# Eleven filler matmuls instead of seven ahead of the expert rows, in a fused attention and mixture-of-experts block

**Trace summary.** One profiled execution on the slowest core, in us unless ns is written; L12 is line 12 of the kernel. 1 busy time (PEld: TensorE's weight loads), 2 busy tenths in 40 slices (PEclk: granted clock), 3 DMA queues, 4 the chain that ended last, 5 costly groups with the idle time before them and its releaser, 6 DMA issues.

```text
span 305.8 us, 6484 instructions
## 1 busy us (share of the span) xinstructions
PE 268.6 (88%) x2173; PEld 127.9 (42%) x2173; DVE 228.0 (75%) x641; ACT 158.7 (52%) x300; POOL 130.0 (43%) x162
## 2 busy tenths in 40 slices
PE   8788998999979999879899998998885688999981
PEld 3433334334525444335344443423653533555541
DVE  7789898779868889998899989428775504666661
ACT  1230367457747557547667665654630017776650
POOL 2101946136766426642634125224075711555454
PEclk9999979999979999979999999999999799999998
DMA  6365337541383441327533311030011243333100
GB/s 224 115 207 156 100 113 232 146 134 52 101 266 120 105 137 56 94 96 234 159 97 95 96 57 55 0 108 0 2 70 69 103 148 98 92 104 103 43 12 0
DMA packets 29592, 32.10 MB, mean 105 GB/s; under 512 B 3720, under 2 KB 23310, under 8 KB 29548
## 3 DMA queue, kind: packets, MB, share of 16 engines
q1 hardware_dynamic: 28024, 28.53, 31.4%
q0 software_dynamic: 1536, 3.16, 3.0%
HBM read 18.67 MB, written 13.13 MB: 104 GB/s over the span
## 4 chain that ended last, share of the span: by engine, by line
PE 45%; DVE 25%; DMA 9%; issue 7%; POOL 5%; ACT 3%; SPq 3%; another core or an unknown queue 1%; POOLq 0%; DVEq 0%; ACTq 0%
DVE mxp L1010 9%; PE ot L624 7%; PE a L770 7%; PE b L540 5%; DMA qst<-m 5%; PE p L556 3%; POOL rows_scr L1549 2%; PE b L791 2%; PE a L514 2%; PE p L601 2%; PE b L781 2%; PE a L521 2%; SPq L426 2%; PE ot L791 1%; PE a L650 1%
## 5 line engine op out<-in xcount | busy, mean ns | idle before, releaser
L837 ACT ACTIVATE pt<-b 128x512 f32<-128x512 f32 x160 | 92.5, 596 | 59.6 <-PE b L540 57.5
L1493 POOL TENSOR_SCALAR_AFFINE_SELECT pt<-pt 128x512 f32<-128x512 f32 x64 | 40.2, 639 | 95.6 <-ACT pt L837 95.4
L1010 DVE TENSOR_REDUCE mxp<-a 128x4 f32<-128x512 f32 x107 | 72.2, 685 | 8.7 <-PE a L521 5.0
L540 PE MATMUL b<-qst,kst 54*128 54x256 bf16 (+3 forms) x256 | 61.5, 308 | 7.1 <-DMA qst<-m 5.3
L624 PE MATMUL ot<-pt,vaug 128*32 128x256 f32 (+3 forms) x512 | 49.1, 458 | 0.4 <-POOL pt L1493 0.4
L514 PE MATMUL a<-kst,qst 48*128 48x128 bf16 (+1 forms) x342 | 41.6, 236 | 3.7 <-DVE mxp L1010 2.9
L540 PEld LDWEIGHTS b<-qst,kst 54*128 54x128 bf16 x256 | 18.1, 95 | 61.1 <-ACT pt L837 32.7
L1010 DVE TENSOR_REDUCE mxp<-b 128x4 f32<-128x512 f32 x53 | 36.3, 685 | 4.5 <-PE b L514 2.4
L1556 POOL DMA_INDIRECT out<-pt x24 | 23.3, 971 | 32.7 <-DVE pt L1378 28.7
L514 PEld LDWEIGHTS a<-kst,qst 48*128 48x128 bf16 x342 | 19.8, 96 | 11.2 <-issue 5.7
L770 PE MATMUL a<-wgu_sb,pt 128*64 x48 | 22.8, 597 | 1.3 <-DVE pt L1392 1.3
(11 more groups left out here) (195 smaller groups left out, 477.3 us busy)
## 6 DMA issues: line engine op xcount, KB each, us to landing
wgu_sb<-in_w_gu SPq DMA_DIRECT2D x16, 256.0 KB, 3.1
rows_scr<-zrow SPq DMA_DIRECT2D x12, 257.0 KB, 3.7
pt<-rows_scr SPq DMA_DIRECT2D x24, 128.5 KB
qst<-q_scr SPq DMA_DIRECT2D x30, 96.0 KB, 3.1
kst<-k_scr SPq DMA_DIRECT2D x30, 96.0 KB, 3.2
wdn_sb<-in_w_dn SPq DMA_DIRECT2D x16, 128.0 KB, 3.3
q_scr<-parts SPq DMA_DIRECT2D x4, 384.0 KB, 2.6
k_scr<-parts SPq DMA_DIRECT2D x4, 384.0 KB, 3.6
```

What stands on the lines that cost most here:

```text
L540: mm = pe.matmul(to[:, col:col + KEY_WIDTH[kt]], kst[rows_z, slot_, kt * P:(kt + 1) * P], qst[rows_z, slot_, kt * P:S], start=True, stop=True,
L837: nc.scalar.activation(pt[:, u % 2, S * i:S * (i + 1)], b_ring[c % len(b_ring)][:, :], ACT.Exp, scale=SCALE).then_inc(b_read, 1)
L1010: nc.vector.tensor_reduce(to, scores, AX.X, ALU.max).then_inc(a_read, 1)
L1493: nc.gpsimd.affine_select(out=v, in_=v, pattern=[[0, HU], [1, P]], compare_op=ALU.is_ge, fill=fill, base=0, channel_multiplier=-1).then_in ...
```

**Old kernel.**

| what | value |
| --- | --- |
| time, median of 3 runs | 307.61 us (307.25 to 308.8) |
| profiled execution, its time | 307.57 us |
| profiled execution, its span | 305.8 us |
| TensorE (PE) busy | 268.6 us, 88% of the span |
| VectorE (DVE) busy | 228.0 us, 75% |
| ScalarE (ACT) busy | 158.7 us, 52% |
| GpSimd (POOL) busy | 130.0 us, 43% |

**Computes.**

```
x = x + attention(layernorm(x), Wq, Wk, Wv, Wo)       # x: (4, 512, 128), causal, rotary
h = layernorm(x)
logits = h @ w_router.T                               # 16 experts, top 1
scores = sigmoid(logits) * one_hot(argmax(logits))
gate, up = split((scores.T[:, :, None] * h) @ gate_up_proj)   # per expert, 2 x 256
expert_out = (up * silu(gate)) @ down_proj
shared = (silu(h @ w_gate.T) * (h @ w_up.T)) @ w_down.T
x = x + shared + expert_out.sum(axis=0)
```

**Modification.** The count of filler matmuls between the last task of the tail (`table`) and the first expert tile goes from 7 to 11. Each has 512 columns in FP32. Nothing else is touched.

```diff
-WARM_TILES = 7
+WARM_TILES = 11
```

**Effect.** Change in run time: +0.97%.

With eleven fillers the kernel took 310.84 us (median of 33 runs, 308.04 to 316.57), against 308.04 us before (median of 33 runs, 305.58 to 314.69). The ratio is 1.0097, with a 95% interval of 1.0075 to 1.0118, which is 3.0 us slower (2.3 to 3.6 us of 308.04). Ratios here leave out disturbed executions; medians do not, so the two can differ.

What follows compares the result with a forecast made beforehand. The prediction took TensorE to set the pace from the first expert tile on, with four added fillers delaying that tile: 307.6 + 2.3 = 309.9 us, 0.7% slower, range 309.0 to 310.6 us.

Steps and rivals of the forecast that it cites:

- The price of a filler: Fillers between the tail and the first expert tile: about 0.87 us each, so four more take about 3.5 us.
- a delay of the first tile is carried to the end: Expert tiles: TensorE sets the pace, busy 4.83 of 5 us in their middle, so nothing wins a first-tile delay back.
- more activity would buy no faster clock: Expert tiles: the granted clock is already 1.00 in their first stretch and middle, so added fillers cannot raise it.
- the delay of 2.3 us: First expert matmul: four more fillers move its start from 251.35 to near 253.7 us.
- the fillers now end just ahead of the data: Before the first transposes: seven fillers end at 249.48 us, then TensorE idles 0.39 and 0.49 us for two tiles' rows.
- 0.22 and 0.69 us: After the fillers: two transposes with landed rows take 0.44 us together; the first expert matmul starts 0.69 us behind the second.
- The time before: Whole kernel with seven fillers: taken as 307.6 us, to which the delay was added.
- The strongest other side: Timed runs: rows land some 2.3 us later than profiled, time stays 307.6 us; chance of within 0.5% was 0.14.

**Why the prediction had the direction right and the size too small.**

The prediction said 309.9 us, 309.0 to 310.6, and slower with a chance of 0.82. It was slower, at 310.84 us, which lies 0.94 us above the forecast and 0.24 us above the range.

**The main cause: the added fillers are TensorE time that stands ahead of the first expert tile, and they end after its rows have landed.** After the change TensorE ran fillers alone from 250 to 255 us, 5.00 of 5 us, and the transposes of the first two tiles no longer waited for any load. With four of the eleven moved into an earlier wait of TensorE the kernel took 307.67 us against 308.58 us (ratio 0.9975, 0.9939 to 1.0010), so it is the place that costs. Three profiles, with seven, eleven and fifteen fillers, have the full clock come back 3.4 to 3.5 us behind the first filler; from that filler to the first expert matmul they took 8.54, 12.02 and 15.40 us, so every four added fillers delayed it by 3.4 to 3.5 us.

**The price of a filler was right.** The prediction had 0.87 us each. In the trace after, the records at full clock start 0.43 us apart, two to a filler, so 0.86 us each and 3.4 us for four. The Trainium skill, on the page "FP8 and Floating Point Precision", section "TensorE Precision Notes", states that true FP32 takes four passes through the array; by that, four times 512 columns at 2.4 GHz are 0.853 us, an estimate with which the trace agrees at 0.86 us.

**That a delay of the first tile is carried to the end was right.** From the first expert matmul to the end of the span the kernel took 54.45 us before and 54.07 us after. With five fillers it was 54.4 us, and with fifteen 54.3; two further profiles of the unchanged kernel had 54.5 and 54.0 us.

**That more activity would buy no faster clock was right.** The expert tiles had a granted clock of 1.00 before, after and with five fillers.

**The step that failed is the delay of 2.3 us.** The ratio gives 3.0 us (2.3 to 3.6), so 2.3 stands at the lower end of its interval; the medians differ by 2.80 us. The forecast's own terms (seven fillers ending at 249.48 us, 3.5 us more, then 0.22 and 0.69 us) put the first expert matmul near 253.9 us and make 2.5 us; it had rounded them down. The delay rested on "the fillers now end just ahead of the data", which gave 1.1 us or so of the added filler time back as waits for rows. That is true of the execution that was profiled, and not of every one. TensorE waits 5.2 us ahead of the last shared-expert product, and its clock falls to half in that wait (1.8 us ahead of its end in the profile after the change) or just behind it (0.2 us in the profile before); when it comes back differs between executions of the same program. In two further profiles of the unchanged kernel it came back at about 243.5 us, before the first filler at 244.65 us, and at 246.75 us, 3.4 us behind the first filler at 243.33 us. In the one with the early clock the tiles waited for their rows, as in the profile that the prediction read. In the one with the late clock the first records started 0.85 us apart rather than 0.43, seven fillers ended behind the rows (the first expert matmul came 3.99 us behind the issue of the first loads, against 3.46 us in the other), and the room was gone, so that four more would cost their whole 3.4 us.

The execution that was profiled after the change was of the second kind: clock back at about 247.7 us, first filler at 244.21 us. Its trace has the two paces side by side, in the weight loads of the fillers (start, duration, [idle before]):

```profile
246.08 0.34 PEld L744 LDWEIGHTS p<-xn2t,wsh_sb 128*128 128x128 f32 x1 [0.52 <-issue]
246.93 0.34 PEld L744 LDWEIGHTS p<-xn2t,wsh_sb 128*128 128x128 f32 x1 [0.52 <-issue]
247.76 0.19 PEld L744 LDWEIGHTS p<-xn2t,wsh_sb 128*128 128x128 f32 x1 [0.49 <-issue]
248.19 0.19 PEld L744 LDWEIGHTS p<-xn2t,wsh_sb 128*128 128x128 f32 x1 [0.24 <-issue]
...
251.19 0.19 PEld L744 LDWEIGHTS p<-xn2t,wsh_sb 128*128 128x128 f32 x1 [0.24 <-issue]
...
254.63 0.19 PEld L744 LDWEIGHTS p<-xn2t,wsh_sb 128*128 128x128 f32 x1 [0.24 <-issue]
```

The last weight load stands 1.60 us ahead of the first expert matmul (254.63 and 256.23). The fourteenth, the last of the seventh filler, starts at 251.19 us, so by the same distance seven fillers would have let that matmul start at 252.79 us. The first loads of rows were issued at 248.68 us, as the sync engine's timeline shows; in the profile of the kernel before it was 247.77 us:

```profile
248.68 5.77 SPq L478 DMA_DIRECT2D pt<-rows_scr  x12
```

```profile
247.77 13.73 SPq L478 DMA_DIRECT2D pt<-rows_scr  x13
```

Where the tiles waited for them, the matmul came 3.35 us (252.24 - 248.89, with five fillers) to 3.58 us (251.35 - 247.77, in the profile before) behind that issue, which would be 252.03 to 252.26 us. In this execution, then, seven would have ended 0.5 us or more too late, and four more cost 256.23 - 252.79 = 3.4 us.

By the same sum the two profiles of seven fillers with an early clock give 2.1 and 2.2 us for four more: the last weight load there started at 248.46 and 249.91 us, with 1.60 and 3.43 us added the matmul would start at 253.49 and 254.94 us, and it started at 251.35 and 252.76. A profile of eleven fillers whose clock did not fall, with four more fillers in the earlier wait, agrees: from the first of the eleven to the first expert matmul it took 10.29 us, where the two took 8.15 and 8.11 us. The measured 3.0 us (2.3 to 3.6) lies between the two kinds. Of the six profiles with five, seven, eleven or fifteen fillers at the end and none ahead, whose programs are alike up to the first filler, three had the clock back before it and three behind it; half of each kind would make 2.8 us. That the mixture makes the 3.0 us is worked out from these, and not shown: six profiles do not tell how often each kind comes, and no run fixed the clock. Four fillers in the earlier wait, put there to hold it, held it in one profile and not in another.

**The time before was a second, smaller term.** The sum started from 307.6 us, the median of three runs; over 33 runs it is 308.04 us. With this error alone the time would have been 310.3 us, and with a delay of 2.8 us alone 310.4 us; both lie within the range, which ends at 310.6 us. It took the two together to leave it.

**The strongest other side did not come.** It had the rows land some 2.3 us later in the timed runs, so that the fillers filled a wait. The cost of 3.0 us, at or above what the profiled room left, speaks against it, and in the profile after the first loads of rows were issued 4.47 us behind the first filler, where it was 4.57 us before.

**What to carry to other kernels.**

Filler work that keeps TensorE busy is free only as long as the wait it fills; put it into a wait that the trace shows on TensorE ahead of the slow step, and not behind the last task. Here four fillers cost nothing in such a wait, and gained nothing clear either (ratio 0.9975, 0.9939 to 1.0010). Room of a microsecond, read from one profile, belongs to that execution: where the clock comes back at another moment from run to run, the work ahead of the wait grows and the room goes, so a second profile of the unchanged kernel should be read before a sum leans on it.

**What the runs showed that was not expected.**

The moment at which the clock comes back is not fixed by the program. In executions with the same instructions up to there, it came back 1.2 us before the first filler in one profile of the unchanged kernel (243.5 and 244.65 us) and 3.4 us behind it in another (246.75 and 243.33 us). The Trainium skill, on the page "TensorE: Matmul & The Clock Gate", section "What's actually happening", states that the gate's check runs freely and is not restarted by a kernel, so the point of change varies from run to run. That it varies agrees with these two traces; the reason no run here shows. The Trainium skill puts the variation there at 500 ns either way; against the first filler the two moments lie 4.6 us apart, and the measurement decides.

A wait of TensorE for the first rows did not bring the clock down: in the profile with five fillers it waited 2.03 us for them, and the expert tiles still had a clock of 1.00. That clock had come back before the fillers, so what five do where it comes back late was not seen.

```profile
250.98 0.30 PE L763 MATMUL p<-ident,pt 128*128 128x128 f32 x1 [2.03 <-DMA pt<-rows_scr]
```
